# Centring the first tile ahead of the queries and multiplying them by its root, with the first key units in four shared banks

## The edit

The first tile is centred (`x - mean`) and not scaled. Its root is put on a diagonal, broadcast over the partitions by a product with ones behind the queries, copied out by ScalarE, and multiplied into the four parts of the first tile's queries by VectorE. ScalarE adds the bias afterwards. The first four key units lie in banks 4 to 7, two to a bank. Their casts start when all four are done, and the third and fourth cast wait for the first and second subtraction. The first scores wait part by part and run ahead of the second tile's transposes. The second tile's last root step moves behind the four subtractions, and ScalarE casts the second context.

```diff
-UNIT_BANKS = (2, 6, 4, 0, 6, 4, 2, 6)
+UNIT_BANKS = (4, 6, 4, 6, 6, 4, 2, 6)
...
+        def unit_columns(u):
+            size = 4 * UNITS[u][1] * NT
+            return (size, 2 * size) if u in (2, 3) else (0, size)
...
             def unit_high(u):
-                act.wait_ge(qt_mm, u + 1)
+                act.wait_ge(qt_mm, max(u + 1, 4))
+                if u in (2, 3):
+                    act.wait_ge(qt_low, u - 1)
...
-            act.wait_ge(bq_set, 1)
-            queries_act(0)
+            act.wait_ge(root_first_mm, 1)
+            act.activation(root_first[:], banks[:, FIRST_ROOT_BANK, 0:TR], ACT.Copy).then_inc(root_first_done, 1)
+            act.wait_ge(bq_set, 2)
+            for n in range(4):
+                half, m = divmod(n, 2)
+                act.wait_ge(q_scaled, n + 1)
+                act.activation(q_pairs[:, half, 0:BT, m], q_pairs[:, half, 0:BT, m], ACT.Identity, bias=bq_rows[:, half, m:m + 1])\
+                    .then_inc(q_act, 1)
             first_context_high()
             unit_high(0)
...
             unit_high(3)
+            second_context_high()
...
             aggregate(mean_var, 1, tiles=(0,))
+            dve.tensor_scalar(x_cent[:, 0, :], x_sb[:, 0, :], mean_var[:, 0, 0:1], None, ALU.subtract).then_inc(norm_done, 1)
             first_guess(slice(0, 1))
             cubic(slice(0, 1))
             newton(slice(0, 1))
-            normalised(0)
+            dve.tensor_scalar(root_diag[:, 0], ident[0:TR, 0:TR], root[:, 0:1], None, ALU.mult).then_inc(diag_first, 1)
...
+            dve.wait_ge(root_first_done, 1)
+            for half in range(2):
+                dve.wait_ge(q_mm, half + 1)
+                for m in range(2):
+                    dve.scalar_tensor_tensor(out=q_pairs[:, half, 0:BT, m], in0=queries_of(0, half), scalar=pair_rows[:, m:m + 1],
+                                             in1=root_first[:].rearrange("p (b t) -> p b t", t=NT), op0=ALU.mult, op1=ALU.mult)\
+                        .then_inc(q_scaled, 1)
             dve.wait_ge(x_loaded[1], 16)
             statistics(x_sb, 1)
...
-            queries_dve(0)
-            newton(slice(1, 2))
-            normalised(1)
             dve.wait_ge(ct_loaded[0], 16)
             dve.wait_ge(pad_set, 1)
             dve.tensor_copy(ct_of(0)[:, 0, 0], ct_raw[:, 0, 0]).then_inc(ct_first_dve, 1)
             for u in range(4):
                 unit_low(u)
-            context_high(1)
+            newton(slice(1, 2))
+            normalised(1)
...
                 for half in range(2):
-                    pe.wait_ge(qt_high, 2 * (half + 1))
-                    pass_of(0, half, 0, 0, True, False)
+                    pass_of(0, half, 0, 0, True, False, qt_high)
                 for half in range(2):
-                    pe.wait_ge(qt_low, 2 * (half + 1))
-                    pass_of(0, half, 1, 0, False, False)
-                token_transpose(1, norm_done, front_tokens)
+                    pass_of(0, half, 1, 0, False, False, qt_low)
                 pe.wait_ge(ct_low, 1)
                 for half in range(2):
                     pass_of(0, half, 0, 1, False, True).then_inc(sc_mm[half], 1)
+                token_transpose(1, norm_done, front_tokens)
...
             for half in range(2):
                 queries(0, half)
+            pe.wait_ge(ones_set, 1)
+            pe.wait_ge(diag_first, 1)
+            pe.matmul(banks[:, FIRST_ROOT_BANK, 0:TR], ones[0:TR, :], root_diag[:, 0], start=True, stop=True).then_inc(root_first_mm, 1)
             keep_clock(WARM_STAY)
...
-            pe.wait_ge(q_dve, 2)
+            pe.wait_ge(q_act, 2)
             key_pair((0, 1), 0)
-            pe.wait_ge(q_act, 2)
+            pe.wait_ge(q_act, 4)
             key_pair((2, 3), 0)
             key_pair((0, 1), 1)
             key_pair((2, 3), 1)
-            pe.wait_ge(qt_low, 1)
             first_scores()
+            pe.wait_ge(qt_low, 4)
             key_pair((4, 5), 0)
```

More of the change, by code:

```diff
@@ L117, in build @@
         pair_rows = main.take("pair_rows", [P, 2], F32)
-        bq_rows = main.take("bq_rows", [P, 2], F32)
+        bq_rows = main.take("bq_rows", [P, 2, 2], F32)
+        root_first = main.take("root_first", [P, TR], F32)
         head_rows = main.take("head_rows", [ROWS, HH, D], F32)
@@ L223, in build @@
         Q_BANKS, FRONT_BANKS = [0, 1], [4, 0]
+        FIRST_ROOT_BANK = 5
         U_BANKS, U_LAST = [6, 7], [2, 3]
@@ L257, in build @@
         xb_done, x_aggr, z_loaded = sem("xb_done"), sem("x_aggr"), sem("z_loaded")
-        q_mm, q_dve, q_act = sem("q_mm"), sem("q_dve"), sem("q_act")
+        q_mm, q_scaled, q_dve, q_act = sem("q_mm"), sem("q_scaled"), sem("q_dve"), sem("q_act")
+        diag_first, root_first_mm, root_first_done, ct_second_high = (
+            sem("diag_first"), sem("root_first_mm"), sem("root_first_done"), sem("ct_second_high"))
         qt_mm, qt_high, qt_low = sem("qt_mm"), sem("qt_high"), sem("qt_low")
@@ L375, in unit_out @@
                 return banks[:, at:at + 2, 0:2 * count * NT].rearrange("p l (b n) -> p l b n", b=count)
-            return banks[:, UNIT_BANKS[u]:UNIT_BANKS[u] + 2, 0:4 * count * NT].rearrange("p v (b n) -> p v b n", b=count)
+            start, end = unit_columns(u)
+            return banks[:, UNIT_BANKS[u]:UNIT_BANKS[u] + 2, start:end].rearrange("p v (b n) -> p v b n", b=count)
         def unit_place(u, part):
@@ L510, in context_low @@
                     pool.wait_ge(ct_first_dve, 1)
+                elif b == 1:
+                    pool.wait_ge(ct_second_high, 1)
                 else:
-                    pool.wait_ge(ct_high, b)
+                    pool.wait_ge(ct_high, b - 1)
                 pool.tensor_tensor(ct_of(b)[:, 1], ct_raw_of(b), ct_of(b)[:, 0], ALU.subtract)\
@@ L618, in queries_act, with second_context_high @@
                     act.activation(q_pairs[:, 1, BT * t:BT * t + BT, m], queries_of(t, 1), ACT.Identity,
-                                   bias=bq_rows[:, m:m + 1], scale=pair_rows[:, m:m + 1]).then_inc(q_act, 1)
+                                   bias=bq_rows[:, 1, m:m + 1], scale=pair_rows[:, m:m + 1]).then_inc(q_act, 1)
+            def second_context_high():
+                act.wait_ge(*ct_arrived(1))
+                act.wait_ge(pad_set, 1)
+                act.activation(ct_of(1)[:, 0], ct_raw_of(1), ACT.Copy).then_inc(ct_second_high, 1)
             act.dma_start(x_sb[:, 1], x[:, 1]).then_inc(x_loaded[1], 16)
@@ L836, in _ @@
             newton(slice(0, 1))
-            normalised(0)
+            dve.tensor_scalar(root_diag[:, 0], ident[0:TR, 0:TR], root[:, 0:1], None, ALU.mult).then_inc(diag_first, 1)
+            dve.wait_ge(small_loaded, 16)
+            dve.wait_ge(pairs_set, 1)
+            for half in range(2):
+                dve.tensor_scalar(bq_rows[:, half], pair_rows[:], bq_sb[:, half:half + 1], None, ALU.mult).then_inc(bq_set, 1)
+            dve.wait_ge(root_first_done, 1)
+            for half in range(2):
+                dve.wait_ge(q_mm, half + 1)
[3 more added lines that the diff above has]
+                        .then_inc(q_scaled, 1)
             dve.wait_ge(x_loaded[1], 16)
             statistics(x_sb, 1)
-            dve.wait_ge(small_loaded, 16)
-            dve.wait_ge(pairs_set, 1)
-            dve.tensor_scalar(bq_rows[:], pair_rows[:], bq_sb[:, 1:2], None, ALU.mult).then_inc(bq_set, 1)
             aggregate(mean_var, 2, tiles=(1,))
@@ L1126, in later_tokens, with pass_of @@
                 return banks[:, XT_BANKS[t], 0:IT * TR].rearrange("p (k r) -> p k r", k=IT)
-            def pass_of(b, half, i, j, first, last):
+            def pass_of(b, half, i, j, first, last, parts=None):
                 for k in range(IT):
+                    if parts is not None:
+                        pe.wait_ge(parts, 2 * half + k + 1)
                     mm = pe.matmul(banks[0:ROWS, score_bank(b, half), 0:KVE],
@@ L1230, in key_pair @@
                 if phase:
-                    pe.wait_ge(qt_half, units[-1] + 1)
+                    pe.wait_ge(qt_half, max(units[-1] + 1, 4))
                 for n, u in enumerate(units):
@@ L1234, in key_pair @@
                     for v in range(2):
-                        out_ap = banks[:, UNIT_BANKS[u] + v, 0:4 * UNITS[u][1] * NT]\
+                        out_ap = banks[:, UNIT_BANKS[u] + v, unit_columns(u)[0]:unit_columns(u)[1]]\
                             .rearrange("p (b l n) -> p l b n", b=UNITS[u][1], l=2)[:, low]
@@ L1253, in _ @@
             key_pair((2, 3), 1)
-            pe.wait_ge(qt_low, 1)
             first_scores()
+            pe.wait_ge(qt_low, 4)
             key_pair((4, 5), 0)
             pe.wait_ge(xt_dve, 1)
-            pe.wait_ge(ct_high, 1)
+            pe.wait_ge(ct_second_high, 1)
             pass_of(1, 0, 0, 0, True, False)
@@ L1281, in _ @@
                 if s == 2:
-                    pe.wait_ge(q_dve, 4)
-                    pe.wait_ge(q_act, 4)
+                    pe.wait_ge(q_dve, 2)
+                    pe.wait_ge(q_act, 6)
```

## The computation

```python
x = x + xattn(layernorm(x), ctx)      # x: 16 x 112 x 256, ctx: 16 x 375 x 256, 16 heads of 16
x = x + ffn(layernorm(x))             # 8 experts mixed by a gate, hidden width 1024

def layernorm(x): return (x - mean(x)) / sqrt(var(x) + 1e-5)
def xattn(q, kv):
    qp = q @ w_q + b_q;  kp, vp = split(kv @ w_kv + b_kv)
    return softmax(qp kp^T / 4) vp @ w_out + b_out          # per head
```

## Where the time went without the edit

| | |
|---|---|
| time, median of 3 runs | 192.97 us (192.51 to 193.11) |
| time of the profiled execution | 192.84 us |
| its span on the slowest core | 191.0 us (all cores: 189.9 to 191.0) |
| TensorE busy | 185.0 us, 97% of the span |
| VectorE, ScalarE, GpSimd busy | 139.5, 99.4, 118.6 us |
| share of TensorE in the chain that ended last | 93% |

### Its profile

How to read it: one execution, slowest core, us unless ns; L and a number is a source line. 1 busy time by engine, 2 the same in 40 slices (tenths; PEclk the granted TensorE clock), 3 DMA queues, 4 the chain that set the end, 5 groups by cost and what they waited for, 6 DMA issues and landing times.

```text
span 191.0 us, 3517 instructions; the slowest of 8 cores (189.9 to 191.0 us)
## 1 busy us (share of the span) xinstructions
PE 185.0 (97%) x1334; PEld 171.9 (90%) x1334; DVE 139.5 (73%) x249; ACT 99.4 (52%) x185; POOL 118.6 (62%) x76
## 2 busy tenths in 40 slices
PE   6989999999999999999999999999999999999994
PEld 6976798889999999999768999999999999999994
DVE  3567877895998797786828499917707889596962
ACT  2066877666566757767663144744643743526200
POOL 4059287687899887856790459879296442545500
PEclk9999999999999999999999999999999999999999
DMA  7833646958569989950054300473876709784001
GB/s 122 236 129 102 222 98 156 262 179 217 159 183 293 308 232 287 291 190 2 2 206 127 102 8 3 118 217 107 291 248 163 290 9 347 204 292 142 0 3 48
DMA packets 13361, 31.50 MB, mean 165 GB/s; under 512 B 1632, under 2 KB 6688, under 8 KB 13344
## 3 DMA queue, kind: packets, MB, share of 16 engines
q1 hardware_dynamic: 13072, 31.15, 54.1%
q10 hardware_dynamic: 272, 0.13, 0.2%
HBM read 31.04 MB, written 0.23 MB: 164 GB/s over the span
## 4 chain that ended last, share of the span: by engine, by line
PE 93%; DVE 3%; issue 1%; ACT 1%; POOL 0%; POOLq 0%
PE banks L298 28%; PE banks L1130 17%; PE banks L301 14%; PE banks L313 13%; PE banks L1171 5%; PE banks L1196 4%; PE banks L1345 3%; PE banks L1225 3%; PE banks L1300 1%; PE banks L1325 1%; PE banks L1335 1%; PE banks L1214 1%; DVE recip_parts L912 1%; DVE ut L819 1%; ACT pt_parts L588 1%
## 5 line engine op out<-in xcount | busy, mean ns | idle before, releaser
L557 POOL TENSOR_TENSOR w_parts<-raw,w_parts 128x1024 fp32r<-128x1024 f32 x20 | 48.7, 2448 | 29.0 <-ACT w_parts L600 24.2
L600 ACT ACTIVATE w_parts<-raw 128x1024 fp32r<-128x1024 f32 x30 | 31.7, 1058 | 26.7 <-PE banks L301 9.9
L513 POOL TENSOR_TENSOR ct_parts<-ct_raw,ct_parts 128x752 fp32r<-128x752 f32 x15 | 27.4, 1824 | 21.9 <-DVE ct_parts L802 13.7
L298 PE MATMUL banks<-ht_parts,w_parts 128*128 128x448 f32 x112 | 34.8, 373 | 0.0
L1130 PE MATMUL banks<-ct_parts,qt_parts 128*112 128x376 f32 x180 | 34.1, 336 | 0.6 <-DVE qt_parts L824 0.6
L1130 PEld LDWEIGHTS banks<-ct_parts,qt_parts 128*112 128x112 f32 x180 | 30.2, 175 | 1.4 <-DVE qt_parts L824 0.8
L298 PE MATMUL banks<-pt_parts,cn_parts 128*128 128x448 f32 (+1 forms) x90 | 30.7, 389 | 0.5 <-DVE ut L819 0.2
L518 POOL TENSOR_TENSOR cn_parts<-cn_raw,cn_parts 128x768 fp32r<-128x768 f32 x15 | 28.0, 1867 | 2.4 <-ACT cn_parts L569 2.3
L301 PE MATMUL banks<-ht_parts,w_parts 128*128 128x224 f32 x112 | 27.6, 267 | 0.0
L581 ACT ACTIVATE probs<-banks,minus_max 112x375 f32<-112x375 f32 x32 | 18.4, 574 | 13.3 <-DVE minus_max L806 13.3
L1029 DVE TENSOR_TENSOR w_parts<-raw,w_parts 128x1024 fp32r<-128x1024 f32 x10 | 15.8, 1588 | 8.2 <-ACT w_parts L600 8.2
(11 more groups left out here) (141 smaller groups left out, 302.2 us busy)
## 6 DMA issues: line engine op xcount, KB each, us to landing
raw<-in_w SPq DMA_DIRECT2D x30, 512.0 KB, 4.7
cn_raw<-in_ctx_n SPq DMA_DIRECT2D x15, 384.0 KB, 5.5
ct_raw<-in_ctx_t SPq DMA_DIRECT2D x15, 375.0 KB, 6.1
z_raw<-in_w SPq DMA_DIRECT2D x2, 512.0 KB, 7.2
cn_last_raw<-in_ctx_n SPq DMA_DIRECT2D x1, 384.0 KB, 6.1
ct_third_raw<-in_ctx_t SPq DMA_DIRECT2D x1, 375.0 KB, 8.4
wq_raw<-in_wq SPq DMA_DIRECT2D x1, 256.0 KB, 3.0
wk_raw<-in_wkt SPq DMA_DIRECT2D x1, 256.0 KB, 5.0
```

The lines of the kernel that those rows point to most:

```text
L298: return pe.matmul(banks[:, bank, 0:2 * width], left(0), both, start=first, stop=last)
L513: pool.tensor_tensor(ct_of(b)[:, 1], ct_raw_of(b), ct_of(b)[:, 0], ALU.subtract)\
L557: pool.tensor_tensor(w_parts[:, slot(n), 1], raw[:, slot(n)], w_parts[:, slot(n), 0], ALU.subtract)\
L600: act.activation(w_parts[:, slot(n), 0], raw[:, slot(n)], ACT.Copy).then_inc(w_high, 1)
```

## Timing with the edit

Run time went up by 1.6%.

| | before | after |
|---|---|---|
| time, median | 192.94 us (192.51 to 193.11, 5 runs) | 196.05 us (195.68 to 196.32, 5 runs) |
| span on the slowest core | 191.0 us | 194.5 us |
| spans of all cores | 189.9 to 191.0 us | 193.4 to 194.5 us |
| mean granted clock of the cores in the profile | 0.998 to 1.000 | 0.991 on every core |
| TensorE busy | 185.0 us | 187.2 us |

The kernel is slower by 3.1 us: the ratio is 1.0157, with a 95% interval of 1.0135 to 1.0179.

A forecast was written before the change was run, and what follows sets the result against it. The prediction took TensorE's queue to set the order in the first 15 us and the casts to bound the first scores. Of about 1.6 us delay it carried 1.4: 192.97 + 1.4 = 194.4 us, range 193.2 to 195.3 us.

The forecast's parts named there:

- Centring early moves nothing: First tile: written centred some 1.5 us earlier, it still waits behind the warm-up products; query products keep their 8.4 us start.
- The longer way of the queries: Behind the query products: broadcast, copy, four multiplications and bias move the key units' casts from 11.37 to near 12.9 us.
- Bound by the casts: First scores: the key units' casts set their pace, so they end near 16.1 us and not 14.5 us.
- 1.5 and 0.3 us: First key units: casts start 1.5 us later, and the third cast's wait for the first subtraction adds about 0.3 us.
- a wait of 0.6 us: First scores: they need no subtraction to start, which removes most of this wait.
- 1.4 of the 1.6 us reach the end: Behind the front: TensorE's listed waits sum to under 1 us, so 1.4 of about 1.6 us delay carries through.

## Afterwards

### Why the prediction was wrong in its size

The direction and the place were right: slower, lost at the front, behind the query products. The predicted time, 194.4 us with a range of 193.2 to 195.3 us, was too low; 196.05 us was measured.

- *Centring early moves nothing, as the warm-up products hold the transposes back.* This held. On the slowest core the centred tile was there at 4.35 us, but the transposes began at 7.36 us and the query products at 8.35 us (8.38 us before).
- *The longer way of the queries puts the casts of the first key units 1.5 us later, near 12.9 us.* This held within 0.2 us: key units at 11.27 us (10.34 us before), casts at 13.05 us (11.37 us before).
- *Bound by the casts, the first scores end near 16.1 us and not 14.5 us.* This step failed: they ended at 17.81 us, and before the change at 14.72 us. It put at nothing what would become of the score products and of the second tile's copy, and both took longer than before. The granted clock fell from the full to the half level near 14.4 us, after TensorE had been busy for only 2.49 of 4.10 us (3.45 of the same 4.10 us before), and ten score products took 3.47 us where they take 2.1 us at the full clock. The copy of the normalised second tile, which the change had moved behind the four low-part subtractions of the key units, where a GpSimd subtraction ran, took 1.96 us instead of 0.41 us and ended at 17.32 us. The next key units began at 17.98 us, 3.33 us later than before. The sum had a smaller flaw as well: its named terms, 1.5 and 0.3 us less most of a wait of 0.6 us, give 1.2 to 1.5 us and not 1.6 us.
- *1.4 of the 1.6 us reach the end.* The idea held, and even fully: from the first late key units (the key products of the later batches) to the end the span was 167.7 us before and after.

The main cause of the measured 3.1 us is the front. From the start of the query products to the first late key units it took 18.15 to 18.41 us on seven of eight cores, instead of 14.92 us. These 3.2 to 3.5 us have three parts.

- 1.2 us is the new way of the queries (broadcast, copy, multiplications and bias one behind the other). With the old way put back and GpSimd's subtraction made to wait for the copy, the front took 15.75 to 15.78 us on the five cores whose clock stayed full. With that wait alone and the new queries it took 16.99 us on the one core whose clock stayed full.
- 0.85 us is the shared banks and the new order of the work together, which is 15.77 us less 14.92 us; no run splits it further. These two parts make 2.05 us, where the forecast had 1.6 us.
- 1.2 to 1.4 us is the two things that no term of the forecast had, the half clock and the stretched copy. They lie side by side in time, and either is enough. With products added in TensorE's idle places, the clock stayed full on six of eight cores, but the front there still took 18.10 to 18.18 us, as TensorE waited for the copy. With GpSimd's subtraction kept behind the copy (0.41 us again), it took 17.99 us or more on the seven cores where the clock fell. With both edits it took 16.94 to 16.99 us on seven of eight cores, in two runs.

That the idle places let the clock fall is borne out by filling them: it fell on eight of eight cores of the changed kernel, and on two, one and one of eight in the three runs with products added.

The Trainium skill's page "SBUF — State Buffer", section "Who interferes with whom", says that a VectorE copy or tensor_scalar in its two-port mode and a GpSimd instruction want the same pair of ports, and that the one that comes second is blocked until the other is done. The trace agrees as to the waiting: the copy ended 0.14 us behind the subtraction (17.32 and 17.18 us), the subtraction kept its 1.80 us, and one wait that kept them apart brought the copy back to 0.41 us. Which of the two came first, the rows do not tell (15.36 and 15.38 us). It can go the other way: in the kernel before, a VectorE cast and another GpSimd subtraction both began at 15.33 us, and there the cast kept its 0.54 us while the subtraction took 2.25 us (1.84 us is the median of its line).

What stays open is why the clock fell on some cores and not on others. How long TensorE had been busy does not settle it: with products added it fell on a core that had been busy for 3.54 of the 4.10 us from 10.4 to 14.5 us, and before the change it did not fall with 3.45 of them. The place in the program seems to matter. In the three runs with products added it fell on the four cores whose query products began at 8.35 us or later, and on none of the twenty where they began at 8.15 us or earlier. With the old way of the queries put back it was another set: it fell on seven of sixteen cores in two runs, with starts from 7.24 to 8.06 us, and not on the six with starts from 8.21 us on. The Trainium skill's page "TensorE: Matmul & The Clock Gate", section "What's actually happening", says that a gate sets the clock by how busy the engine has lately been, and that its looking is not started anew with the kernel. That fits cores that differ with one program, but no run here shows at which moments it looks.

### What to carry to other kernels

A new wait on the path of a busy TensorE has to be priced twice: by its own length, and by what the clock does afterwards to the products behind it. Here the clock fell after waits that had left the engine busy for 2.49 of 4.10 us, and the ten products that followed took 1.4 us more. When an instruction of VectorE moves, look at what GpSimd does at its new place, since its old duration may not hold there. And when an edit that removes a seen loss brings nothing, look for a second bound that ends at the same time, and remove both before the first is called harmless.

### What the runs showed of the hardware

- A VectorE tensor_scalar of 112x256 between two SBUF tiles took 0.41 us by itself and 1.95 to 1.98 us beside a GpSimd subtraction that began at the same time; the subtraction took 1.80 us in both cases.
- Where a VectorE and a GpSimd instruction begin together, either can be the one that takes longer. In the kernel before, it was the GpSimd subtraction that took longer (2.25 us, median 1.84 us), and the VectorE cast beside it kept its 0.54 us.
- The fall of the clock need not come where TensorE idles longest. On seven cores of the changed kernel it came in the first scores, behind waits of 0.7 us at most. On the eighth, whose query products had begun 1.4 us earlier, it came 4 us later, after the engine had waited 0.95 us for the copy, and that core paid for both.
